# An embedding tower of 26 tables: layers 2 and 3 in another form, a later first copy of spread ids, and another order after the last gram

### What does this kernel compute?

```python
e = stack([tbl_f[ids[:, f]] for f in range(26)], axis=1)          # 512 x 26 x 128
c = concatenate([dense[:, None, :], e], axis=1)                   # 512 x 27 x 128
g = einsum('bfd,bgd->bfg', c, c)[:, iu, ju]                       # 351 pairs f < g
h = concatenate([dense, g, dense], axis=1)                        # 512 x 607
h = maximum(h @ W_top1 + b_top1, 0)                               # 512 x 512
h = maximum(h @ W_top2 + b_top2, 0)                               # 512 x 256
y = h @ W_top3                                                    # 512 x 1
```

### Which lines change?

Layer 2 keeps the samples on partitions: `h1` is the stationary operand and 256 columns of `w2` move, so a tile takes four calls of 256 columns in place of eight of 128. For tiles 0 to 2 VectorE adds the bias; for the last tile a matmul with the identity puts it into PSUM first. Layer 3 is one VectorE instruction that takes the maximum with 0, multiplies by `w3` and sums along the row; three `relu_h2` and all `layer3` calls go from ScalarE and TensorE. The results, one column a tile, are turned by a 32 x 32 block transpose and stored as rows of 32 floats, three tiles ahead of the last. ScalarE issues the first `ids_wide` copy after GpSimd's iota, not at the start. For the last tile, the second half of layer 2 of tile 2 moves behind the first half of gram 3, and layer 1 is interleaved otherwise with the turned pairs. Sample b sits at partition b mod 128 of tile b / 128, where it sat at partition b / 4 of tile b mod 4; the inputs `dense`, `ids` and `small_ids` are laid out for that on the host.

```diff
-WARM = 9
-WARM_NARROW = 31
-KEEP = 6
+WARM = 7
+WARM_NARROW = 33
+KEEP = 4
...
+        h2 = sb("h2", [P, N2])
+        weighed = sb("weighed", [P, N2])
+        y = sb("y", [P, Q])
+        y_turned = sb("y_turned", [P, 2, Q])
+        b2, w3 = wide2[:, 0, :], wide2[:, 1, :]
+        out_tiles = out.rearrange("(t k q) o -> t k (q o)", t=TILES, q=Q)
...
-        h2_ps = [layer_ps[:, 2, 0:P], layer_ps[:, 3, CHUNKS * P:(CHUNKS + 1) * P]]
+        h2_ps = layer_ps[:, 2, 0:N2]
...
+            sp.dma_start(ids_sb[:], ids).then_inc(ids_landed, 16)
...
+            sp.dma_start(wide2[:], rows2[None, :, :].to_broadcast([P, 2, N2])).then_inc(wide2_landed, 16)
...
-            sp.wait_ge(y_copied, TILES)
-            sp.dma_start(out.rearrange("b o -> o b"), y[:]).then_inc(y_stored, 16)
-            sp.wait_ge(y_stored, 16)
+            sp.wait_ge(y_turned_ready, 1)
+            for t in range(LAST):
+                sp.dma_start(out_tiles[t], y_turned[t:P:Q, 0, :]).then_inc(y_stored, 16)
+            sp.wait_ge(y_turned_ready, 2)
+            sp.dma_start(out_tiles[LAST], y_turned[LAST:P:Q, 1, :]).then_inc(y_stored, 16)
+            sp.wait_ge(y_stored, 16 * TILES)
...
+            def bias_layer2():
+                pe.wait_ge(wide2_landed, 16)
+                pe.wait_ge(h2_biased, LAST)
+                pe.matmul(h2_ps, identity[:], b2, start=True, stop=False)
+            def layer2(t, ns):
 
                 pe.wait_ge(w2_landed, 16)
-                if t > 0:
-                    pe.wait_ge(y_copied, t)
-                for m in ms:
-                    for n in ns:
-                        if n % 2 == 0:
-                            pe.wait_ge(h1_relued[n // 2], t + 1)
-                        last = pe.matmul(h2_ps[m], w2s[:, n, m * P:(m + 1) * P], h1[:, n, :],
-                                         start=(n == 0), stop=(n == C1 - 1))
-                    if n == C1 - 1:
-                        last.then_inc(h2_done[m], 1)
-            def layer3(t):
-                pe.wait_ge(vec_landed, 16)
-                for m in range(C2):
-                    pe.wait_ge(h2_relued[m], t + 1)
-                    last = pe.matmul(y_ps, w3[:, m:m + 1], h2[:, m, :], start=(m == 0), stop=(m == C2 - 1))
-                last.then_inc(y_done, 1)
+                if 0 < t < LAST:
+                    pe.wait_ge(h2_biased, t)
+                for n in ns:
+                    if n % 2 == 0:
+                        pe.wait_ge(h1_relued[n // 2], t + 1)
+                    last = pe.matmul(h2_ps, h1[:, n, :], w2s[:, n, :], start=(n == 0 and t < LAST), stop=(n == C1 - 1))
+                if n == C1 - 1:
+                    last.then_inc(h2_done, 1)
...
-            layer3(0)
...
-            layer2(1, range(C2), range(C1))
+            layer2(1, range(C1))
...
-            layer2(2, [0], range(C1))
             transposes(3, 4)
-            layer2(2, [1], range(C1))
+            layer2(2, range(2))
 
 
             wait_for_tile(LAST)
             gram_part(LAST, early)
-            layer3(2)
+            layer2(2, range(2, C1))
             layer1_dense(LAST)
             gram_part(LAST, late)
+            bias_layer2()
             keep_warm(KEEP)
             turn_last_pairs(0)
             keep_warm(KEEP_MORE)
-            layer1_last_pairs(0, range(C1 // 2))
+            layer1_last_pairs(0, [0])
             turn_last_pairs(1)
-            layer1_last_pairs(0, range(C1 // 2, C1))
+            layer1_last_pairs(0, [1])
             turn_last_pairs(2)
+            layer1_last_pairs(0, [2, 3])
             for n in range(C1):
                 layer1_last_pairs(1, [n])
                 layer1_last_pairs(2, [n])
-            layer2(LAST, range(C2), range(2))
-            layer2(LAST, range(C2), range(2, C1))
-            layer3(LAST)
+            layer2(LAST, range(C1))
...
+            act.wait_ge(row_index_ready, 1)
             act.dma_start(ids_wide[:, 0], small_ids[0:1, :].to_broadcast([P, TILES * P])).then_inc(wide_landed[0], 16)
...
-            relu_h1(2, both)
-            copy_groups([(3, 3)])
-            relu_h2(2, [0])
-            copy_groups([(3, 4)])
-            relu_h2(2, [1])
+            relu_h1(2, [0])
+            copy_groups([(3, 3), (3, 4)])
             for c in range(CHUNKS):
                 act.wait_ge(pairs_turned, TILES + c)
                 act.copy(pairs[:, LAST % 2, c, :], last_pairs_ps[c]).then_inc(pairs_copied, 1)
             relu_h1(LAST, [0])
-            relu_h2(LAST, [0])
...
+            def finish(t):
+                dve.wait_ge(wide2_landed, 16)
+                dve.wait_ge(h2_done, t + 1)
+                summed = h2_ps
+                if t < LAST:
+                    if t > 0:
+                        dve.wait_ge(y_summed, t)
+                    dve.tensor_tensor(h2[:], h2_ps, b2, ALU.add).then_inc(h2_biased, 1)
+                    dve.wait_ge(h2_biased, t + 1)
+                    summed = h2[:]
+                dve.scalar_tensor_tensor(weighed[:], summed, 0.0, w3, ALU.max, ALU.mult,
+                                         accum_out=y[:, t:t + 1]).then_inc(y_summed, 1)
+            def turn_results(i, tiles):
+                dve.wait_ge(y_zeroed, 1)
+                dve.wait_ge(y_summed, tiles)
+                dve.transpose(y_turned[:, i, :], y[:]).then_inc(y_turned_ready, 1)
...
-            copy_y(0)
+            finish(0)
             copy_groups([(3, 0), (3, 1)])
             turn_gram(2)
             halve_gram(2)
-            copy_y(1)
+            finish(1)
+            relu_h1_upper(2)
             copy_groups([(3, 2), (3, 3), (3, 4)])
-            copy_y(2)
+            finish(2)
+            turn_results(0, LAST)
             turn_last_gram(0, FIRST + SHIFTS)
             halve_last_gram(0)
             turn_last_gram(FIRST + SHIFTS, G)
             for c in range(1, CHUNKS):
                 halve_last_gram(c)
             relu_h1_upper(LAST)
-            relu_h2_upper(LAST)
-            copy_y(LAST)
+            finish(LAST)
+            turn_results(1, TILES)
```

More of the change, by code:

```diff
@@ L59, with dlrm_tower @@
 CHUNKS = 3
-def dlrm_tower(nc, dense, ids, small_ids, small, tables, w1_dense, w1_pairs, w2, vectors, out):
-    B, D = dense.shape
+def dlrm_tower(nc, dense, ids, small_ids, small, tables, w1_dense, w1_pairs, w2, bias1, rows2, out):
+    TILES, D = dense.shape[1:]
     F = len(small) + 1 + len(tables)
-    TILES = B // P
     N1, N2 = w1_dense.shape[2], w2.shape[2]
@@ L109, in dlrm_tower @@
         w2s = sb("w2s", [P, C1, N2])
-        vec = sb("vec", [P, C1 + C2 + C2])
+        b1 = sb("b1", [P, C1])
+        wide2 = sb("wide2", [P, 2, N2])
         h1 = sb("h1", [P, C1, P])
[L112 to L115, removed]
+        h2 = sb("h2", [P, N2])
[4 more added lines that the diff above has]
+        out_tiles = out.rearrange("(t k q) o -> t k (q o)", t=TILES, q=Q)
         table_halves = table[:, :, :, :].rearrange("v j c d -> v j (c d)").bitcast(BF16)
@@ L139, in dlrm_tower @@
         by_sample = grams[:, :, :].rearrange("b a s -> b (a s)")[:, 0:SLOTS * G].rearrange("b (f g) -> b g f", g=G)
-        y_ps = layer_ps[0:1, 2, P:2 * P]
         ids_landed = sem("ids_landed")
@@ L157, in dlrm_tower @@
         w2_landed = sem("w2_landed")
-        vec_landed = sem("vec_landed")
+        b1_landed = sem("b1_landed")
+        wide2_landed = sem("wide2_landed")
         identity_zeroed = sem("identity_zeroed")
@@ L171, in dlrm_tower @@
         h1_relued = [sem(f"h1_relued_{e}") for e in ("act", "dve")]
[L172 to L175, removed]
+        h2_done = sem("h2_done")
+        h2_biased = sem("h2_biased")
+        y_zeroed = sem("y_zeroed")
+        y_summed = sem("y_summed")
+        y_turned_ready = sem("y_turned_ready")
         y_stored = sem("y_stored")
@@ L213, in _ @@
         def _(sp):
-            sp.dma_start(ids_sb[:], ids.rearrange("(p t) f -> p t f", t=TILES)).then_inc(ids_landed, 16)
+            sp.dma_start(ids_sb[:], ids).then_inc(ids_landed, 16)
             for j in range(RESIDENT):
@@ L227, in _ @@
                 if j == 1:
-                    sp.dma_start(dense_sb[:], dense.rearrange("(p t) d -> p t d", t=TILES)).then_inc(dense_landed, 16)
+                    sp.dma_start(dense_sb[:], dense).then_inc(dense_landed, 16)
             sp.dma_start(w1d[:], w1_dense).then_inc(w1d_landed, 16)
-            sp.dma_start(vec[:], vectors).then_inc(vec_landed, 16)
+            sp.dma_start(b1[:], bias1).then_inc(b1_landed, 16)
+            sp.dma_start(wide2[:], rows2[None, :, :].to_broadcast([P, 2, N2])).then_inc(wide2_landed, 16)
             sp.dma_start(w1p[:], w1_pairs).then_inc(w1p_landed, 16)
             sp.dma_start(w2s[:], w2).then_inc(w2_landed, 16)
-            sp.wait_ge(y_copied, TILES)
-            sp.dma_start(out.rearrange("b o -> o b"), y[:]).then_inc(y_stored, 16)
-            sp.wait_ge(y_stored, 16)
+            sp.wait_ge(y_turned_ready, 1)
[4 more added lines that the diff above has]
+            sp.wait_ge(y_stored, 16 * TILES)
         @block.gpsimd
```

(53 more changed lines are left out.)

### What did one profiled run look like?

How to read it: one execution, slowest core, us unless ns; L and a number is a source line. 1 busy time by engine, 2 the same in 40 slices (tenths; PEclk the granted TensorE clock), 3 DMA queues, 4 the chain that set the end, 5 groups by cost and what they waited for, 6 DMA issues and landing times.

```text
span 110.7 us, 3867 instructions
## 1 busy us (share of the span) xinstructions
PE 103.5 (93%) x1700; PEld 78.8 (71%) x1700; DVE 65.2 (59%) x122; ACT 38.1 (34%) x65; POOL 66.1 (60%) x75
## 2 busy tenths in 40 slices
PE   4989999999999999699999998999999999978992
PEld 4974545454545549589788897989797999867880
DVE  4059999999999999999330570067105713109022
ACT  4022094628080809433412024424162264200230
POOL 2077777776777767777877777677777771000000
PEclk9999999999999999999999999999999999999999
DMA  2999999999999999997222222222212221000000
GB/s 44 206 264 231 226 255 232 233 242 247 220 232 232 225 227 216 211 204 208 62 52 49 56 71 50 53 53 58 67 50 53 47 68 33 6 0 6 0 0 1
DMA packets 5736, 13.81 MB, mean 125 GB/s; under 512 B 1844, under 2 KB 1844, under 8 KB 5720
## 3 DMA queue, kind: packets, MB, share of 16 engines
q1 hardware_dynamic: 3400, 8.85, 35.0%
q0 software_dynamic: 2176, 4.46, 16.9%
q10 hardware_dynamic: 144, 0.26, 1.4%
HBM read 13.57 MB, written 0.00 MB: 123 GB/s over the span
## 4 chain that ended last, share of the span: by engine, by line
PE 52%; POOL 21%; DMA 13%; issue 9%; DVE 2%; ACT 1%
POOL rows L249 21%; PE layer_ps L354 13%; PE gram L323 11%; PE layer_ps L306 10%; DMA rows<-table,ids_sb 8%; PE layer_ps L384 7%; DMA ids_sb<-ids 4%; PE turned L268 4%; PE gram L306 2%; PE layer_ps L393 2%; DVE grams L626 1%; PE layer_ps L334 1%; ACT cols L540 1%; ACT pairs L524 0%; PE turned L399 0%
## 5 line engine op out<-in xcount | busy, mean ns | idle before, releaser
L249 POOL DMA_INDIRECT rows<-table,ids_sb x68 | 65.3, 960 | 24.8 <-issue 20.4
L641 DVE TENSOR_SCALAR onehot<-ids,row_number 125x512 bf16<-125x512 f16 x72 | 23.3, 393 | 4.6 <-ACT ids L530 4.6
L490 DVE COPY cols<-turned 128x512 f32<-128x512 f32 (+1 forms) x6 | 5.8, 960 | 15.1 <-PE turned L268 15.1
L323 PE MATMUL gram<-cols 128*32 128x28 f32 x1024 | 13.1, 196 | 1.5 <-issue 0.8
L490 ACT COPY cols<-turned 128x512 f32<-128x512 f32 (+1 forms) x14 | 13.0, 942 | 4.4 <-PE turned L268 4.4
L323 PEld LDWEIGHTS gram<-cols 128*32 128x32 f32 x1024 | 11.0, 109 | 3.8 <-issue 2.7
L354 PE MATMUL layer_ps<-pairs,w1p 126*128 126x128 f32 x96 | 12.1, 279 | 0.3 <-ACT pairs L524 0.2
L354 PEld LDWEIGHTS layer_ps<-pairs,w1p 126*128 126x128 f32 x96 | 11.3, 192 | 0.8 <-issue 0.4
L293 PE MATMUL gram<-onehot,table 125*128 125x512 bf16 x48 | 11.4, 379 | 0.4 <-DVE onehot L641 0.4
L268 PE MATMUL turned<-identity,rows 128*128 128x128 f32 x68 | 10.6, 276 | 1.0 <-DMA rows<-table,ids_sb 1.0
L653 DVE TENSOR_TENSOR rest<-table 125x1024 f32<-125x1024 f32 (+1 forms) x10 | 11.4, 1150 | 0.0
(11 more groups left out here) (57 smaller groups left out, 99.9 us busy)
## 6 DMA issues: line engine op xcount, KB each, us to landing
table<-table SPq DMA_DIRECT2D x9, 448.0 KB
ids_wide<-small_ids SPq DMA_DIRECT2D x8, 256.0 KB, 7.7
rows<-table,ids_sb POOLq DMA_INDIRECT x68, 7.4
w1p<-w_pairs SPq DMA_DIRECT2D x1, 756.0 KB
w1d<-w_dense SPq DMA_DIRECT2D x1, 512.0 KB, 10.3
w2s<-w SPq DMA_DIRECT2D x1, 512.0 KB
table<-table SPq DMA_DIRECT2D x9, 52.0 KB
ids_wide<-small_ids ACTq DMA_DIRECT2D x1, 256.0 KB, 5.4
```

The costliest lines, as they stand in the source:

```text
L249: pool.indirect_dma_start(rows[:, t, n, :], None, tables[n], bass.IndirectOffsetOnAxis(ap=ids_sb[:, t, f - 1:f].bitcast(U32), axis=0)).the ...
L323: last = pe.matmul(gram_rows[Q * k:Q * (k + 1), q, 0:G], one, one[:, 0:G], start=True, stop=True)
L490: copy(cols[:, t, :, f0:f0 + n].rearrange("d b f -> d f b"), turned[:, b, 0:n, :]).then_inc(group_copied[b], 1)
L641: dve.tensor_scalar(onehot[:, j % HOTS, c, :], ids16[0:VP, j % 2, :], row_number[:, c:c + 1], None, ALU.is_equal).then_inc(onehot_ready, 1)
```

### What were the times without the change?

| what | number |
|---|---|
| time, median of 3 runs | 111.45 us |
| the profiled execution: its own time / its span | 112.49 us / 110.7 us |
| PE busy / POOL busy / DVE busy / ACT busy | 103.5 / 66.1 / 65.2 / 38.1 us |
| granted TensorE clock | 0.9 or more of full speed in all 40 slices |
| `ids_sb<-ids`, 52 KB, issue to landing | 4.9 us |
| `ids_wide<-small_ids`, 256 KB, first, issue to landing | 5.4 us |
| in the chain that ended last: POOL rows L249, from 5.91 us on | 21% of the span |
| in that chain: DMA `rows`, which PE waited for, 36.48 to 45.66 us | 9.17 us, PE idle for 1.0 |
| in that chain: PE from 45.70 us on | 52% of the span |
| last part of gram 3 ends, transposes on DVE begin | 99.72 us |

### What happened to the run time?

The kernel now needs 2.5% more time.

The changed kernel took 114.31 us (median of 4 runs, 113.74 to 115.26) against 111.67 us for the kernel before (4 runs): a ratio of 1.0247, 95% interval 1.0194 to 1.03. It is slower by 2.5%. Ratios here are of undisturbed runs alone, so they need not be the quotient of two medians. The profiled execution took 114.14 us, with a span of 112.3 us.

A forecast was written before the change was run, and what follows sets the result against it. The prediction took TensorE's in-order queue and the gathers together to bound the end. From 111.45 us it took 1.5 for sooner ids and 1.0 behind the last gram: about 109.0 us, range 107.6 to 110.5.

The forecast's parts named there:

- what the change takes from TensorE ahead of the last rows: Two layers 3 of about 0.5 us and thinner layers 2: worth at most 0.4 us unless the gathers start sooner.
- The strongest way to slower: Ids land no sooner, spread ids 2 us later, shifting TensorE past its slack; 128-byte stores finish slowly: about 112.2 us; slower 0.04.
- the ids: At the start: without the spread ids beside them, ids land up to 2.5 us sooner than 4.9; 1.5 us counted.
- the end: After the last gram: shorter layer 1 wait, layer 2, and relu, layer 3 and copy; 1.0 us less in all.
- the last rows land at 93.1 us: Gathers run to 90.7 us, plus the shortest landing of 2.4 us; TensorE turns the rows at 93.53.
- The 1.0 us that it waited for rows at 45.66 us: TensorE's wait in mid-kernel, expected to absorb the later start of the look-ups.
- by under a microsecond: How much later the look-ups would begin, absorbed by TensorE's 1.0 us wait for rows at 45.66 us.
- To the start of layer 2: After the last gram, layer 1 loses a wait of about 0.3 us.
- Layer 2 in four calls of 256 columns: After the last gram, layer 2 falls from 2.02 to about 1.8 us.
- From layer 2 to the finished results: Relu, layer 3 and copy become one VectorE pass (about 0.5 us) and a block transpose (0.15): 0.5 us less.

### Why was the prediction wrong?

The prediction was 109.0 us, faster by a little over 2%; the kernel became slower by 2.5% (ratio 1.0247, interval 1.0194 to 1.03).

**Main cause: TensorE ran out of instructions in the last gram.** Its instructions come in packets of 16384 bytes, one for each block of 256 instructions. Half a gram is 256 instructions (128 weight loads and 128 matmuls) and takes 1.2 us; the next block takes longer to come. In the kernel before, a block began at 95.30 us, a packet moved from 96.43 to 97.52, and the next block began at 98.94, 3.6 us after the first. What that costs depends on where a block ends. The change takes 75 of 2850 instructions out ahead of the last gram (layers 2 and 3 became shorter on TensorE, and half of a layer 2 moved behind the gram's first half), and a block end slid to 22 instructions before the gram, the next to 117 matmuls into it. There TensorE stood 2.16 us, where the kernel before had one gap of 0.78 us, and behind the gap the granted clock was at half, so that four matmuls of layer 2 took 2.08 us in place of 1.03 and eight of layer 1 1.45 in place of 1.05. The number that shows it: with 18 dummy matmuls more, which shift the block ends by 72 instructions and leave the order and form of the other work as they are, the changed kernel lost the gap and the slow clock, and its ratio fell from 1.0247 to 1.0023 (interval 0.9987 to 1.0058) although it did 1.25 us more work; with the dummies overlapped it was 0.9997 (0.996 to 1.0035). Taken the other way, the kernel before, with 72 warm-up instructions fewer and nothing of the change, had a gap of 2.26 us at the same count of instructions and a ratio of 1.0378 (1.0297 to 1.0459).

The Trainium skill, in "Runtime: NRT & Kernel Launch", section "Instruction fetch mechanics", says that instructions are refilled in blocks of 16 KiB, 256 instructions, each fetched while the one before runs; the 16384-byte packets and the gaps at 193 + 256 k instructions here agree with the size of a block. It also calls the cost of a block end "mostly hidden"; here the measurement decides, with gaps of up to 2.26 us.

**The step that failed** is the one that priced what the change takes from TensorE ahead of the last rows (two layers 3, thinner layers 2) as "worth at most 0.4 us": a gain or nothing. Removing these instructions cost time, because it moved the block ends: 2.2 to 2.5 per cent, by the fall from 1.0247 to 1.0023 and 0.9997, or 2.5 to 2.8 us of the 5.3 between forecast and median. The gap of 0.78 us with no releaser stood in the trace of before, and the sum has no term for it. The strongest way to slower that was named (late spread ids, slow stores of 128 bytes, 112.2 us) was another one. Two terms of the sum were too large besides, the ids by about 1.5 us and the end by 0.5.

**The ids: 1.5 us forecast, no gain measured.** That the ids land sooner was right and undersized: 1.9 us in place of 4.9, gathers 3 us sooner. But with the later copy of the spread ids alone, the kernel before had a ratio of 1.001 (0.9949 to 1.0071). The gathers did not set the end: the prediction worked out that the last rows land at 93.1 us, TensorE turned them at 93.53, and it took their closeness for a bound. With the gathers 3 us sooner, TensorE still turned the last group at 93.25 us. It is TensorE's stream that arrives then. Of the 1.5 us by which the last gram of the changed kernel began sooner in the trace (93.08 us, not 94.62), the late copy alone gave 0.3 (94.35). The 1.0 us that it waited for rows at 45.66 us did vanish in the trace, but the late copy cost as much: the look-ups, which the prediction put back "by under a microsecond", ran 1.2 us later from their second set of matmuls on (11.05 us, not 9.85), and at 46.2 us TensorE stood where it had stood before. The trace of before was also of an execution of 112.49 us, 0.8 over the median; whether the wait belongs to the median run isn't shown.

**Behind the last gram: 1.0 us forecast, 0.5 measured.** To the start of layer 2 it was 0.4 us less (0.3 forecast). Layer 2 in four calls of 256 columns took 1.97 us against 2.02 in eight of 128: half the weight loads, the same columns, and nearly the same time; 1.8 was forecast. From layer 2 to the finished results it was 0.85 us against 1.23 (0.5 less forecast, 0.4 measured). The end of the span came 1.9 us after the last DMA issue began, against 1.6; that the four rows of 128 bytes are the reason is only argued.

**What is left of the change without the gap** is no measurable gain: 0.9997, with 0.45 us of dummies in it. Taking those off gives an estimate of 0.996; with the interval of 0.996 to 1.0035 around 0.9997, that it lies below 1 is not shown. The kernel before carries a gap of its own, 0.78 us in its trace, and was not run without it, so this does not compare the two at an equal supply of instructions either. One more loss is in the trace: the last gram waited 0.39 us for VectorE's copy of a group of rows, which now stands behind a relu that ScalarE did before.

Open is why the packet in the changed kernel moved as late as 3.2 us after the block end before it (at 90.89 us). Over the eight traces, with packets and block ends taken in order and the first of each left out, half of the packets came 0.7 to 1.4 us after the last instruction of a block had begun, some up to 3 us ahead of it and some up to 5 us behind. Had this one come as that half did, then with its own 0.97 us to land and 1.39 us to the restart TensorE would have gone on, by estimate, at 93.8 to 94.5 us, and it stopped at 94.06: a gap of 0.5 us at most. With 3 dummy matmuls more it came 3.8 us after, and the gap stayed.

### What carries over to other kernels?

When a long in-order TensorE stream has bursts of tiny matmuls, look for idle time with no releaser inside them and for 16 KB on the instruction queue at that moment; count the instructions to it. If it stands at a multiple of 256 from another, a change of the number of instructions anywhere ahead can move the time either way (here 72 fewer cost 3.8%, 72 more gave back 2.2%), so compare two versions only after trying each with some dummy or fewer warm-up instructions in front. Before a wait is priced as a gain, check in the profile that the engine would not have arrived at the next point at the same time anyway.

### What did the runs show of the hardware?

- TensorE's instructions arrived in 13 packets of 16384 bytes; gaps stood at 1729, 2241, 3009 and 3265 instructions in seven kernels and ended 1.2 to 1.5 us after the packet. A block used up in 3.1 us (95.20 to 98.28 us, changed kernel with 18 dummies) was followed by the next 0.17 us later, at 98.46.
- After a gap of 2.16 us the granted clock was at half from about 96 us and back in the stretch from 99 us; after one of 2.21 us, in the profiled run with 3 dummies, it stayed up, and behind one of 1.40 us, in the changed kernel with 15 wide and 8 narrow warm-ups, it fell. So the fall doesn't follow from the length of the gap alone.
- 36 small matmul instructions on the same 32 partitions took 1.25 us; spread over four groups of 32 they took 0.45 us.
- The ids of 52 KB landed in 1.9 us when the 256 KB of spread ids were issued 0.85 us later, and in 4.9 us beside them.
